# A four-layer cross-attention block: order of the first loads, value biases prepared once, GpSimd paced by VectorE, and a new interleaving

**Profile.** The page is one execution under the profiler, slowest core; times in us unless marked ns, Lnnn a source line. Parts: engine busy times, 40 slices in busy tenths (PEclk is TensorE's granted clock), DMA queues, the critical chain, the costliest instruction groups (busy, mean ns, idle before and its releaser), DMA issues.

```text
span 234.6 us, 5533 instructions; the slowest of 8 cores (229.3 to 234.6 us)
## 1 busy us (share of the span) xinstructions
PE 213.0 (91%) x2133; PEld 181.9 (78%) x2133; DVE 135.6 (58%) x301; ACT 121.2 (52%) x276; POOL 109.0 (46%) x109
## 2 busy tenths in 40 slices
PE   7699569999989999999979999989799999795995
PEld 6466458877878889988668898979689988685994
DVE  3447436995578389368555755855457656854301
ACT  2312503322613656639576767865766777454730
POOL 3117125664130564769346864458586543364200
PEclk9999958999999999999999999999999999997699
DMA  5999923135326365765733343165532530530301
GB/s 122 292 285 228 265 83 91 40 118 156 118 40 203 136 137 142 199 134 134 198 118 115 110 138 91 18 212 142 175 102 85 161 109 4 146 97 28 92 0 45
DMA packets 10986, 29.96 MB, mean 128 GB/s; under 512 B 2384, under 2 KB 3280, under 8 KB 10704
## 3 DMA queue, kind: packets, MB, share of 16 engines
q1 hardware_dynamic: 10816, 29.09, 43.4%
q0 software_dynamic: 144, 0.52, 0.8%
HBM read 29.35 MB, written 0.26 MB: 126 GB/s over the span
## 4 chain that ended last, share of the span: by engine, by line
PE 64%; DMA 11%; DVE 11%; issue 4%; POOL 3%; ACT 3%; DVEq 2%; SPq 0%; ACTq 0%; POOLq 0%
PE ps L445 59%; DMA spread<-in_spread_rows 6%; DMA second_area<-in_ctx 3%; DMA raw<-in_qow 3%; PE ps L890 2%; POOL w_lo L1602 2%; DVE st L1214 1%; DVE c_lo L1517 1%; PE ps L455 1%; ACT v_hi L1065 1%; PE ps L651 1%; DVE probs L1380 1%; POOL rs L1529 1%; DVE second_area L1223 1%; PE ps L726 1%
## 5 line engine op out<-in xcount | busy, mean ns | idle before, releaser
L1602 POOL TENSOR_TENSOR w_lo<-raw,w_hi 128x512 fp32r<-128x512 f32 x54 | 69.9, 1307 | 47.0 <-ACT w_hi L1189 46.8
L1189 ACT CAST w_hi<-raw 128x512 fp32r<-128x512 f32 x54 | 32.8, 626 | 4.3 <-PE ps L445 2.9
L445 PE MATMUL ps<-first_area 128*128 128x256 f32 (+5 forms) x108 | 22.0, 374 | 0.9 <-DVE first_area L1227 0.4
L1595 POOL TENSOR_TENSOR vb<-vrow 128x256 f32<-128x256 f32 x16 | 11.8, 736 | 21.8 <-DMA vrow<-in_vrows 19.5
L445 PEld LDWEIGHTS ps<-first_area 128*128 128x128 f32 (+4 forms) x108 | 15.7, 184 | 6.4 <-issue 3.3
L1127 ACT COPY kT<-ps 128x512 f32<-128x512 f32 x16 | 9.4, 591 | 19.9 <-PE ps L445 19.9
L1517 DVE SCALAR_TENSOR_TENSOR c_lo<-ps,consts_sb,spread 128x256 fp32r<-128x256 f32 x32 | 14.0, 478 | 8.7 <-ACT spread L1175 8.6
L1155 ACT ACTIVATE second_area<-ps,consts_sb 128x256 f32<-128x256 f32 x32 | 13.4, 473 | 6.3 <-PE ps L445 6.2
L445 PE MATMUL ps<-v_hi,w_hi 128*128 128x256 f32 x80 | 15.0, 312 | 1.7 <-issue 0.9
L1529 POOL TENSOR_TENSOR rs<-mv,minus_half 128x1 f32<-128x1 f32 x14 | 8.1, 584 | 16.7 <-DVE mv L1218 16.6
L1175 ACT ACTIVATE spread<-ps,consts_sb 128x256 fp32r<-128x256 f32 x32 | 13.4, 472 | 4.8 <-PE ps L445 4.7
(11 more groups left out here) (182 smaller groups left out, 479.3 us busy)
## 6 DMA issues: line engine op xcount, KB each, us to landing
raw<-in_qow SPq DMA_DIRECT2D x16, 512.0 KB, 3.7
raw<-in_kvw SPq DMA_DIRECT2D x9, 512.0 KB, 5.1
vrow<-in_vrows SPq DMA_DIRECT2D x16, 256.0 KB, 4.3
kv_ring<-in_kvw SPq DMA_DIRECT2D x7, 512.0 KB, 3.8
raw<-in_fc SPq DMA_DIRECT2D x4, 512.0 KB, 3.8
first_area<-in_sq SPq DMA_DIRECT2D x1, 1280.0 KB, 14.1
second_area<-in_sq SPq DMA_DIRECT2D x1, 1024.0 KB, 19.9
consts_sb<-in_consts SPq DMA_DIRECT2D x1, 834.0 KB, 9.2
```

The costliest lines, as they stand in the source:

```text
L445: return pe.matmul(out, lhsT, rhs, start=start, stop=stop, **kw)
L1189: act.copy(w_hi[half][:, n % SPLIT_RING], raw_half(n, half)).then_inc(s[f"hi_made_{half}"], 1)
L1595: gp.tensor_tensor(vb[:, m % 2, :], vrow[:, 0, :], vrow[:, 1, :], ALU.subtract).then_inc(s["vb_made"], 1)
L1602: gp.tensor_tensor(w_lo[half][:, n % SPLIT_RING], raw_half(n, half), w_hi[half][:, n % SPLIT_RING].bitcast(F32), ALU.subtract)\
```

**Starting point.**

| | before |
|---|---|
| times of 3 runs, us | 235.16, 251.39, 251.97 |
| profiled execution: its time, us | 236.39 |
| its span on the slowest core (1), us | 234.6 |
| spans of the 8 cores, us | 229.3 to 234.6 |
| mean granted TensorE clock, slowest core / core 6 | 0.971 / 0.992 |
| busy TensorE / VectorE / ScalarE / GpSimd, us | 213.0 / 135.6 / 121.2 / 109.0 |
| DMA: bytes, mean rate | 29.96 MB, 128 GB/s |

**Reference program.**

```python
# 1: RWKV-like layer
xn = ln(x); sx = shift(xn) - xn
x5 = xn + sx * (maa_stack + lora(xn + sx * maa_x))        # five mixes: k, w, v, r, g
w = exp(-exp(time_decay + tanh(x5[1] @ dw1) @ dw2))
r, k, v, g = x5[3] @ Wr.T, x5[0] @ Wk.T, x5[2] @ Wv.T, silu(x5[4] @ Wg.T)
# scan over the 64 tokens, 32 heads of an 8x8 state
out = r_t . (u * k_t v_t + s);  s = k_t v_t + w_t * s
x += (groupnorm(out) * g) @ Wo.T;  x += sigmoid(xr @ fWr.T) * (relu(xk @ fWk.T)**2 @ fWv.T)
# 2: 16-head cross attention to ctx;  3: 256x256 channel attention with 1x1 convolutions
# 4: twice, for (1) and (2):
h = layer_norm(x)
q, k, v = h @ wq + bq, ctx @ wk + bk, ctx @ wv + bv        # 16 heads of 128
k, v = concat(k, bias_k), concat(v, bias_v)               # one extra key and value
x = x + softmax(q k / sqrt(128)) v @ wo + bo
x = x + gelu(layer_norm(x) @ w_fc1 + b_fc1) @ w_fc2 + b_fc2
```

**Modification.** It does six things. (1) The rows of the value biases are loaded once, as 16 rows on 16 partitions, subtracted once on GpSimd, written to DRAM as `value_biases`, and from there each pair's row is broadcast to 128 partitions into a ring of four; GpSimd's 16 subtractions of 128x256 go. (2) GpSimd issues the load of `spread` ahead of its first additions of part a, behind the inverse deviations 0 and 2 and the value biases, and the queue of the other loads waits for that load's arrival before it goes on to the rest of the constants, `wsq_b` and the other square matrices; `Wg` gets a load of its own ahead of that. (3) The semaphores of variance and inverse deviation are split by half of the tokens, and for the norms 1, 3, 4, 5, 6 GpSimd, after each inverse deviation, waits until VectorE has normalised that half. (4) 10 instead of 8 idle products ahead of the last MLP. (5) 5 further idle products after its transposes. (6) New orders on all four engines.

```diff
-KV_RING, RAW_RING, SPLIT_RING = 2, 3, 3
-IDLE_PRODUCTS = 8
+KV_RING, RAW_RING, SPLIT_RING, VB_RING = 2, 3, 3, 4
+IDLE_PRODUCTS = 10
+AWAKE_PRODUCTS = 5
     "tensor":
-        "aaaaakaakaaaaaaaakrekrkkirarerkkrerrkkrkkkkrrkseskkfhkfkhekfkhkfhffhhkfhkfhbkkkkbkkkkkbkkkkkbkkbkbbb"
+        "aaaaakaakkaaaaaakaarairekkrkkrererrrkkrkkrkerkskskkfkhfkkhfekhkffhfhhkfhkfhbbkkkkkkkbkkkkkkkbkkbkbbb"
...
     "gpsimd":
-        "aadkaaekrrerkrrkrrrkkskkekxwwkxkxwkxwbkxwxwkwxlwxwxwkxwxwwxwwxxwkxxwxlwxwxwwxkwxwxwwxxxwwlxx",
+        "akkedaaarrrrerrrrsswewxwxwxxbbwwxxxwwllxwxwxwxwwxwwxxxwxwxllwxwxwwxwxwxwwxxxxwllwx",
...
+    biases = nc.dram_tensor("value_biases", (ALL_PAIRS, 2 * K3), F32).ap()
...
+        vrow = raw[0:ALL_PAIRS, RAW_RING - 1, 0:4 * K3].rearrange("p (n x) -> p n x", n=2)
+        vdiff = raw[0:ALL_PAIRS, RAW_RING - 1, 4 * K3:6 * K3]
...
             def load_vrow(m):
-                if m >= 1:
-                    sp.wait_ge(s["vb_made"], m)
-                load(vrow_in, (vrow[:], vrows[m].partition_broadcast(P)))
+                if m == 0:
+                    sp.wait_ge(s["vb_made"], 1)
+                    load(biases_kept, (biases, vdiff))
+                    sp.wait_ge(biases_kept, 16)
+                if m >= VB_RING:
+                    sp.wait_ge(s["v_read"], m - VB_RING + 1)
+                load(vb_in[m % VB_RING], (vb[:, m % VB_RING, :], biases[m].partition_broadcast(P)))
...
             load(lora_in, (lora_sb, lora))
+            load(vrow_in, (vrow, vrows))
             load_kv(0)
             load(wkv_in, (wsq_a[:, 1:3], sq[:, 1:3]))
             load(wr_in, (wsq_a[:, 0:1], sq[:, 0:1]))
             load(s0_in, *((s0[:, c], s0_dram[:, c]) for c in HALVES))
             load_kv(1)
+            load(wg_in, (wsq_a[:, 3:4], sq[:, 3:4]))
+            load_vrow(0)
+
+            sp.wait_ge(spread_in, 16)
             load(rest_in, (consts_sb[:, FIRST_CONSTS:], consts[:, FIRST_CONSTS:]))
-            load(wa_in, (wsq_a[:, 3:], sq[:, 3:SQ_A]))
-            load_vrow(0)
             load(wb_in, (wsq_b, sq[:, SQ_A:]))
+            load(wa_in, (wsq_a[:, 4:], sq[:, 4:SQ_A]))
...
+                yield "stay awake still"
+                for j in range(J):
+                    pe.wait_ge(PH[j].sem, PH[j].at("turn 2"))
+                for _ in range(AWAKE_PRODUCTS):
+                    mm(ps[:, KB, 0:P], eye, eye)
...
-            def inverse_deviation(n):
-                for j in range(J):
-                    gp.wait_ge(var_made[n], j + 1)
-                    gp.tensor_tensor(rs[:, n, j:j + 1], mv[:, n, j, 1:2], minus_half[:, 0:1], ALU.pow).then_inc(rs_made[n], 1)
+            def inverse_deviation(n, j):
+                gp.wait_ge(var_made[n][j], 1)
+                gp.tensor_tensor(rs[:, n, j:j + 1], mv[:, n, j, 1:2], minus_half[:, 0:1], ALU.pow).then_inc(rs_made[n][j], 1)
+
+            def for_half(n, j):
+
+                inverse_deviation(n, j)
+                gp.wait_ge(VH[j].sem, VH[j].at(f"xn {n}"))
...
-                for m in range(ALL_PAIRS):
-                    yield f"value bias {m}"
-                    gp.wait_ge(vrow_in, 16 * (m + 1))
-                    if m >= 2:
-                        gp.wait_ge(s["v_read"], m - 1)
-                    gp.tensor_tensor(vb[:, m % 2, :], vrow[:, 0, :], vrow[:, 1, :], ALU.subtract).then_inc(s["vb_made"], 1)
+                yield "value biases"
+                gp.wait_ge(vrow_in, 16)
+                gp.tensor_tensor(vdiff, vrow[:, 0, :], vrow[:, 1, :], ALU.subtract).then_inc(s["vb_made"], 1)
```

More of the change, by code:

```diff
@@ L84 @@
     "tensor":
-        "aaaaakaakaaaaaaaakrekrkkirarerkkrerrkkrkkkkrrkseskkfhkfkhekfkhkfhffhhkfhkfhbkkkkbkkkkkbkkkkkbkkbkbbb"
-        "kkfhkkkkkfkhfkhkkkkkkkkfkkhfhkkkfkhkkqkklqkkplvqoplvqoqlpqlvqplvoplvqoplvpopvovookkkkkfhkkqkklqkklpq"
-        "kvlpqolvqpoqlvplqvpolvqpovlpovpovooflhllllllllllll",
+        "aaaaakaakkaaaaaakaarairekkrkkrererrrkkrkkrkerkskskkfkhfkkhfekhkffhfhhkfhkfhbbkkkkkkkbkkkkkkkbkkbkbbb"
+        "kfhkkkkfhfhkkkkkkkkkfkkkhkfhkkkkfkhkkqkklqkkplvqoplvqoqlpqvlpqlvpolvqpovlpovpovookkkkkfkhkkqkklqkkqp"
+        "lvlqoplvqopqlvplqpvolpvqovlpovpovoolfhlllllllllllll",
     "scalar":
-        "aaaaaaaaakaieskakeekssskfhfeheexfhfkhwkwxbkxwbkbbbxbwkxfwhkxwfhkfxwhkwfhxwqxlqwpxvlqwpxvlwqwqxplwqvp"
-        "lqvwpxlvlkqxplvpwxpvxvwxkwfhxwqxwlqpwlqxvwqpxllvwqpxkqwvplqvpwllvxpqxvlpvpwxvwfxhxllll",
+        "aaaaaaaakakiaesaekekssskfehkfhewfhexfhwkxbkxwbkbbbxwbwkxfhwxfkhxkfwhwkfhxwqxlqwpxlvwqpxvwkqlxwqlpwqv"
+        "plqvwpxllvpqxvlpxvpwxvwxkwfhxwqwxlqxwpqvwlqkxplvwqlpxqwlvpqlvpwxplvqxvlpvpxwvxxfhwllll",
     "vector":
-        "aaaaeaaaaaaerrrrrrkrrrrrarkrrrrrkrsskfhffhkhfhffhhfhkbbkbbkbbbkfhfhfhkfhkfhkfhfhlklpllvpklvpllpvlpvl"
-        "pvplpvvvlfhfhlklpllplvlpvplvplvlppvklvpvvlffhhllll",
+        "aaaeaaaaeaakarrrrrrrrrrkrrrrrrrrskasfkhffhhffhfhhkfhkbbbkbkbbbfkhfhfhkfhfkhkfhfhkllpllpvvlplplvplvlp"
+        "kvplvpvvlfhfhlklpllvlppvlplkpvlpvlpvlvpvvlfhfhllll",
     "gpsimd":
-        "aadkaaekrrerkrrkrrrkkskkekxwwkxkxwkxwbkxwxwkwxlwxwxwkxwxwwxwwxxwkxxwxlwxwxwwxkwxwxwwxxxwwlxx",
+        "akkedaaarrrrerrrrsswewxwxwxxbbwwxxxwwllxwxwxwxwwxwwxxxwxwxllwxwxwwxwxwxwwxxxxwllwx",
 }
@@ L156, in program @@
         kv_ring = sb("kv_ring", [P, KV_RING, WP])
-        vrow = sb("vrow", [P, 2, 2 * K3])
-        vb = sb("vb", [P, 2, 2 * K3])
+        vb = sb("vb", [P, VB_RING, 2 * K3])
         v_hi = sb("v_hi", [P, C * T], F32R)
@@ L313, in program @@
         mixed_values = ps[:, CB:CB + 2, 0:T].rearrange("p t (hd q) -> p t hd q", hd=2)
-        x_in, c_in, cols_in, rest_in, lora_in, wkv_in, wr_in, wa_in, s0_in, spread_in, mask_in, wb_in, brow_in = (sem(n + "_loaded") for n in (
-            "x", "ctx", "first_constants", "other_constants", "lora", "weights_k_v", "weights_r", "weights_a", "states", "spread", "mask", "weights_b", "rows"))
+        x_in, c_in, cols_in, rest_in, lora_in, wkv_in, wr_in, wg_in, wa_in, s0_in, spread_in, mask_in, wb_in, brow_in = (sem(n + "_loaded") for n in (
+            "x", "ctx", "first_constants", "other_constants", "lora", "weights_k_v", "weights_r", "weights_g", "weights_a", "states", "spread", "mask", "weights_b", "rows"))
         kv_in = [sem(f"kv_weights_loaded_{i}") for i in range(KV_RING)]
-        vrow_in, stored = sem("value_rows_loaded"), sem("stored")
+        vrow_in, biases_kept, stored = sem("value_rows_loaded"), sem("value_biases_kept"), sem("stored")
+        vb_in = [sem(f"value_biases_loaded_{i}") for i in range(VB_RING)]
         raw_in = [sem(f"raw_weights_loaded_{i}") for i in range(RAW_RING)]
@@ L325, in program @@
         NORMS = 7
-        var_made = [sem(f"variance_made_{n}") for n in range(NORMS)]
-        rs_made = [sem(f"inverse_deviation_made_{n}") for n in range(NORMS)]
+        var_made = [[sem(f"variance_made_{n}_{j}") for j in range(J)] for n in range(NORMS)]
+        rs_made = [[sem(f"inverse_deviation_made_{n}_{j}") for j in range(J)] for n in range(NORMS)]
         folded, fold_read = sem("values_folded"), sem("fold_read")
@@ L533, in part_a @@
                 yield "g"
-                pe.wait_ge(wa_in, 16)
+                pe.wait_ge(wg_in, 16)
                 pe.wait_ge(VA.sem, VA.at("mixp 3"))
@@ L607, in half @@
                 yield "out"
+                pe.wait_ge(wa_in, 16)
                 pe.wait_ge(V_.sem, V_.at("y"))
@@ L1217, in stats @@
                 ve.drain()
-                ve.tensor_scalar(mv[:, n, j, 1:2], mv[:, n, j, 1:2], EPS, None, ALU.add).then_inc(var_made[n], 1)
+                ve.tensor_scalar(mv[:, n, j, 1:2], mv[:, n, j, 1:2], EPS, None, ALU.add).then_inc(var_made[n][j], 1)
             def normalise(dst, src, n, j):
-                ve.wait_ge(rs_made[n], j + 1)
+                ve.wait_ge(rs_made[n][j], 1)
                 return ve.tensor_scalar(dst[:, j, :], src[:, j, :], mv[:, n, j, 0:1], rs[:, n, j:j + 1], ALU.subtract, ALU.mult)
@@ L1444, in part_k @@
                     ve.wait_ge(s["v_made"], m + 1)
-                    ve.wait_ge(s["vb_made"], m + 1)
+                    ve.wait_ge(vb_in[m % VB_RING], 16 * (m // VB_RING + 1))
                     ve.tensor_tensor(v3[:, :, 2 * m:2 * m + 2, :].rearrange("p h hd x -> p h (hd x)"), tok(VB3),
-                                     vb[:, m % 2:m % 2 + 1, :].broadcast_to([P, 2, 2 * K3]), ALU.add).then_inc(s["v_read"], 1)
+                                     vb[:, m % VB_RING:m % VB_RING + 1, :].broadcast_to([P, 2, 2 * K3]), ALU.add).then_inc(s["v_read"], 1)
             def part_l():
@@ L1536, in part_s @@
             def part_s():
-                yield "rs 1"
-                inverse_deviation(1)
+                for j in range(J):
+                    yield f"rs 1 {j}"
+                    for_half(1, j)
             def part_b():
-                yield "rs 3"
-                inverse_deviation(3)
+                for j in range(J):
+                    yield f"rs 3 {j}"
+                    for_half(3, j)
             def part_l():
                 for t in range(3):
```

(11 more changed lines are left out.)

**After the run.** The edit saved 3.9% of the run time.

The changed kernel took 226.27 us (median of 4 runs, 226.23 to 226.41). Against the kernel before the ratio is 0.9608, 95% interval 0.9581 to 0.9635, so it is 3.9% faster, about 9.2 us; against the run of 235.16 us alone, which the prediction was set against, it is 8.9 us. Some executions of the kernel before fell in a state with a lower clock on part of the chip (251.39 and 251.97 us), and ratios and medians here leave such executions out for every kernel.

A forecast was written before the change was run, and what follows sets the result against it. The prediction took TensorE to bound the kernel, busy 213.0 of 234.6 us. Its terms 3.5 + 2.8 + 1.0 + 0.7 made 8.0 us, about 6.7 taken: from 235.2 to 228.5 us, range 224.0 to 234.0 in 8 of 10 cases.

The forecast's parts named there:

- the sum: Whole kernel: 3.5 + 2.8 + 1.0 + 0.7 = 8.0 us, of which about 6.7 was taken.
- The wait for `spread` ends earlier, 3.5 us.: Start: of TensorE's wait until 31.3 us about 3.5 can go, as VectorE's first scan operand was ready at 27.8.
- The clock behind the wait, 2.8 us.: After the wait for `spread`: lower granted clock lost 0.8 + 2.0 = 2.8 us, which should mostly go.
- Idle products at the end, net 1.0 us.: End: clock of 0.56 lost 2.2 us; seven more idle products take 2.3, about half under existing waits; net 1.0 won.
- Biases and GpSimd's wait, 0.7 us for both: GpSimd: bias subtractions, 11.8 us, mostly off the path; with its wait, away from the normalising, 0.7 us for both.
- The new orders, counted as nothing.: Instruction orders on the engines: the prediction's sum has no term for them.
- Not all cores lose as much, so I take 6.7 of 8.0 us.: All cores: not all lose as much to the clock, shortest span 229.3 us, so about 6.7 of 8.0 us counts.
- The way to slower: Start: queued loads deliver constants and square matrices too late, clock drops, GpSimd blocks, end at 240 us; slower by over 2% 0.06.

**Why the prediction was right in its main cause and too small in its sum.**

The main cause of the measured outcome, 235.2 to 226.27 us, is the load of the `spread` matrices. Before, it was issued at 16.7 to 17.9 us while the loads together moved about 250 GB/s, and took 11.9 to 13.4 us; TensorE waited 3.0 to 4.5 us for it, and on five of eight cores its clock then fell to its lower level of 1.2 GHz for most or all of the next 3 us (0.50 to 0.58 granted between 30 and 33 us). With only the loads changed, the kernel took 231.67 us instead of 236.75, ratio 0.9738 (0.9663 to 0.9814), and between 30 and 40 us the clock stayed at 1.00. With only this taken from the changed kernel it took 231.72 us instead of 226.27, and all of that was lost ahead of the first residual of layer 1. So about 5 of the 9.2 us are this one part, in both directions.

The step that failed is the sum: it has no term for the new orders of the instructions, which is to say nothing for them, and it then takes 1.3 us off because not every core loses the clock. The orders were worth 1.4 us without any clock, and more with it; and the slowest of eight counts in full. The points below give both.

The Trainium skill, TensorE: Matmul & The Clock Gate, Part 1, says that the throttled state is the default and that activity releases it. By that rule a stretch in which TensorE stands idle can cost the clock. The trace agrees: the falls at the start (0.53 on the slowest core) and ahead of the last MLP (0.56) lie behind waits of 4.5 and 2.2 us, and in the changed kernel, where these are filled or short, the clock is 1.00 on all cores in every stretch up to 222 us.

Point by point:

- **The wait for `spread` ends earlier, 3.5 us.** Right in kind, too small. It was bounded by an operand of VectorE at 27.8 us, as if TensorE's first product needed it. It did not: with the loads alone the first product started at 25.2 to 26.1 us, and after the whole change at 26.43 instead of 31.34 on core 1, 4.9 us.
- **The clock behind the wait, 2.8 us.** Right, within 0.4 us. With the term above the start makes 6.3 us; core 1 had gained 7.3 us by the first residual of layer 1, of which 4.9 are the earlier product and 2.4 are left for the clock.
- **Idle products at the end, net 1.0 us.** The size was near, the reason wrong. The prediction took the number of products for what counts. More of them in the old order changed nothing: 236.26 us against 236.75, ratio 0.9974 (0.9939 to 1.001). They stood behind the idle 2.16 us; on three cores the clock fell there all the same, and on the slowest core it did not, so the time was set elsewhere. In the changed kernel they fill that wait. Without the additional ones the clock fell on all eight cores, and the last stage, from the first residual ahead of the last MLP to the last one of the kernel, took 20.5 us in the mean instead of 19.3. The time was then 228.01 us, whose ratio (0.9601, 0.9527 to 0.9675) does not show the difference; the traces do.
- **Biases and GpSimd's wait, 0.7 us for both; the subtractions "mostly off the path".** Too small. GpSimd's wait alone is worth 1.2 us in the mean of the cores and 1.5 in the medians (227.77 us without it): a normalising beside GpSimd's subtraction takes 1.27 to 1.36 us instead of 0.41. And once `spread` comes early the bias subtractions are on the path: TensorE waited 1.9 to 2.2 us for GpSimd on three cores with the loads changed alone, and these were that run's three slowest (229.1 to 230.5 us, against 226.4 to 227.4). In the changed kernel TensorE waits for GpSimd nowhere. Both show behind the start too: from the first residual of layer 1 to the second one ahead of the first MLP of layer 4 the kernel before took 99.7 to 100.0 us, the changed one 98.5 to 98.6, with the orders of before as well on five of eight cores; without GpSimd's wait it took 99.1 to 99.2 on seven. The biases were not tried by themselves.
- **The new orders, counted as nothing.** This term was missing, and its absence is the step that failed. The orders of before in the changed kernel gave 229.59 us, 3.3 us more in the medians; as the intervals of the two ratios overlap (0.9563 to 0.9727 and 0.9581 to 0.9635), that is an upper reading. The traces show two parts. About 1.4 us are lost without any fall of the clock: 0.7 between the first residuals ahead of the two MLPs of layer 4 (47.3 instead of 46.6 us), whose cause is open, and 0.5 to 0.6 in the last stage (19.9 instead of 19.3), where VectorE no longer makes both halves' statistics before it normalises the first. The other part is the clock, which fell to 0.66 to 0.69 ahead of the last MLP on four cores and made their last stage 21.4 us.
- **"Not all cores lose as much, so I take 6.7 of 8.0 us."** The wrong way to count, and the other step that failed: it took 1.3 us off a sum of 8.0 where about 9 came. The slowest of eight sets the time, and before it was the core that lost in two places at once (234.6 us, clock 0.971). After, all cores keep 0.999 or more and lie within 1.7 us. What a change takes away from the worst core counts in full: the span of core 1 fell from 234.6 to 223.4 us, 11.2 us, while the mean of the eight fell by 8.2; the time gained less than core 1 did because another core is now the last.
- **The way to slower**, loads that arrive too late, did not happen: in the changed kernel TensorE was busy 13.00 of 13.00 us between 17 and 30 us on seven of eight cores.

The range of 224.0 to 234.0 us held the time; its forecast, 228.5, was a gain of 6.7 us where 8.9 came against the same run and 9.2 by the ratio. That the idle products' 1.0 us came near the 1.2 us measured is luck, as it was worked out from their number and not from their place. Taken away singly and read in medians, the parts make 12 us: 5.5 (loads), 3.3 (orders), 1.7 (idle products) and 1.5 (GpSimd's wait). In the mean of the cores' spans they make 3.8, 2.4, 1.6 and 1.2, together 9.0, where the whole change made 8.2. So most of the excess is that each edit alone hurts some cores more than others, and the slowest is what a time shows.

**What to carry to other kernels.**

When an early load holds up the bottleneck engine, look at what shares the DMA engines with it: here an issue about 5.5 us earlier, together with other loads held back until it had arrived, turned 11.9 to 13.4 us into 5.2 to 7.5. Put idle products into a gap and not behind it: behind it they won nothing, and ten of them took 3.60 us on a core whose clock had fallen, instead of 2.40; and they can hold up the instruction that comes next (1.7 us in one trace). An order that leaves short gaps is not enough by itself: the new order with 8 idle products and none behind the transposes lost the clock on all eight cores, with gaps of 0.97, 0.71 and 1.35 us on one of them. In a kernel on eight cores, add up what the worst core loses, not the average one.

**What the runs showed of the hardware that was not expected.**

A fall of the clock depends on more than the length of the idle stretch: before, with the same program, the granted clock between 30 and 40 us was 0.66 on core 1, 0.83 on core 0 and 1.00 on core 6, whose waits for `spread` were 4.5, 3.6 and 3.2 us; but core 4 waited only 3.0 us and had 0.76, and core 3 waited 3.5 us and kept 1.00. With the load of `spread` late again in the changed kernel, cores 2 and 6 both waited 3.6 us, and had 0.69 and 1.00. Cores 1 and 6 lost 0.029 and 0.008 of the mean clock in the same execution. And VectorE's normalising in fp32 beside GpSimd does not merely slow down: in two pairs read from the run without GpSimd's wait it started 0.07 and 0.14 us behind GpSimd's subtraction and ended 0.15 us behind its end (1.34 beside 1.26 us, 1.28 beside 1.27), where alone it takes 0.41.
